# Two expert stages of a graph-and-expert network: scaled rows added to the residual in DRAM, the last two slots added by one-hot products

## The edit

A result row is scaled by its gate when it leaves PSUM: a third chain of one-hot products brings each place's gate, in three bf16 parts, to `slot_gate`, and in `L1_ffn` ScalarE scales the down bias likewise. The graph stages store `resid` to `acc_rows` in DRAM as its tiles are done. The scatters of slots 0 to 26 add to the rows in DRAM: all to `acc_rows` in `L1_ffn`, one after another; in `L2_ffn` those of odd slots to `other_rows`, which is zeroed in the first stage. After slot 26 SyncE loads the sums into `resid` (in `L2_ffn` also `other_sums`, which GpSimd adds). The rows of slots 27 and 28 stay on the chip: they are split into `late_hi` and `late_lo`, and TensorE adds them to the tiles by one-hot products, which VectorE adds to `resid` from PSUM. The sums over the attention weights of `L2_gnn` are moved from the end to the beginning of `L1_ffn`, and a part of them to ScalarE and GpSimd. Spare places are written to one block of 128 rows instead of one of their own per slot.

```diff
+LATE = 2
+STORED = SLOTS - LATE
...
-        y_rows = nc.dram_tensor("y_rows", [2 * NP + SLOTS * P, D], F32).ap()
+        acc_rows = nc.dram_tensor("acc_rows", [NP + P, D], F32).ap()
+        other_rows = nc.dram_tensor("other_rows", [NP + P, D], F32).ap()
...
+        def attention_hi(a):
+            a.wait_ge(ms.y_ready, mb["L1_ffn"]["y_ready"] + SLOTS)
             for kb in range(KD):
-                vstep(v, v.tensor_scalar(rep_hi[:, kb, :], ones[:], attn_w[:, 1, kb:kb + 1], None, ALU.mult))
+                ins = a.activation(rep_hi[:, kb, :], ones[:], ACT.Copy, scale=attn_w[:, 1, kb:kb + 1])
...
+        def load_sums(q, x, rows, to, parity):
+            begun = mb[x]
+            q.wait_ge(ml[x].y_stored[parity], begun["stored"][parity] + 16 * ((STORED + 1 - parity) // 2))
+            for c, (t0, w_) in enumerate(GROUPS):
+                q.dma_start(to[:, t0:t0 + w_, :], rows[t0 * P:(t0 + w_) * P, :].rearrange("(t p) n -> p t n", p=P)).then_inc(
+                    y_loaded[c], 16)
+
         def load_results(q, x):
...
+            q.wait_ge(ml[x].acc_stored, ACC_SET + mb[x]["acc_stored"] + 16 * TILES)
+            if x == "L1_ffn":
+                q.wait_ge(ml[x].y_stored[1], mb[x]["stored"][1] + 16 * (STORED // 2))
+            else:
+                load_sums(q, x, other_rows, other_sums, 1)
+            load_sums(q, x, acc_rows, resid, 0)
+
+        def store_resid(q, x):
+
+            for r in range(TILES):
+                q.wait_ge(gs.mixed_taken, gb[x]["mixed_taken"] + r + 1)
+                q.dma_start(acc_rows[r * P:(r + 1) * P, :], resid[:, r, :]).then_inc(ms.acc_stored, 16)
...
             ins.then_inc(s.mapped, 1)
+            pe.wait_ge(s.hot_ready, begun["hot_ready"] + 3)
+            for i in range(2 * TILES):
+                ins = pe.matmul(psum[:, 7, 0:3 * SLOTS], place_hot[:, i, :],
+                                gate_vals[:, i, :, :].rearrange("p c k -> p (c k)"), start=i == 0, stop=i == 2 * TILES - 1)
+            ins.then_inc(s.mapped, 1)
...
             down_(SLOTS - 1)
+
+            def late(t, i, stop):
+                hot = late_hot[x][:, i, t, :]
+                o = psum[:, LATE_BANKS[t % len(LATE_BANKS)], 0:D]
+                pe.matmul(o, hot, late_hi[x][:, i, :], start=i == 0, stop=False)
+                return pe.matmul(o, hot, late_lo[x][:, i, :], start=False, stop=stop)
+
+            ahead = len(LATE_BANKS)
+            pe.wait_ge(s.h_kept, begun["h_kept"] + SLOTS * NH_)
+            pe.wait_ge(s.late_hot, begun["late_hot"] + LATE)
+            pe.wait_ge(s.split_step, begun["split_step"] + SPLIT_STEPS["late_lo0"])
+            for t in range(ahead):
+                late(t, 0, False)
+            pe.wait_ge(s.split_step, begun["split_step"] + SPLIT_STEPS["late_lo1"])
+            for t in range(TILES):
+                if t >= ahead:
+                    pe.wait_ge(s.y_kept, begun["y_kept"] + SLOTS + t - ahead + 1)
+                    late(t, 0, False)
+                late(t, 1, True).then_inc(s.y_ready, 1)
             if x == "L2_ffn":
-                pe.wait_ge(s.h_kept, begun["h_kept"] + SLOTS * NH_)
+                pe.wait_ge(s.y_kept, begun["y_kept"] + SLOTS + ahead + 1)
                 gram_tensor(pe, "L3a")
...
+            def scale_bias(k, parity, half):
...
+                a.activation(bias_down[parity][:], bias_down[parity][:], ACT.Copy,
+                             scale=slot_gate[:, k:k + 1] if isinstance(k, int) else slot_gate[:, bass.ds(k, 1)]).then_inc(
+                    s.down_bias_scaled, 1)
...
+            for i in range(LATE):
+                a.wait_ge(s.y_kept, begun["y_kept"] + STORED + i + 1)
+                a.copy(late_hi[x][:, i, :], slot_y[:, (STORED + i) % 2, :]).then_inc(s.split_step, 1)
+            if x == "L1_ffn":
+                attention_hi(a)
             weights_hi(a, NEXT[x])
...
+            v.wait_ge(s.split_step, begun["split_step"] + SPLIT_STEPS["gate_parts"])
+            for c in range(3):
+                ins = v.tensor_tensor(gate_vals[:, :, c, :], slot_hot[:], each(gate_parts[:, c], SLOTS), ALU.mult)
+            ins.then_inc(s.hot_ready, 1)
...
             def keep_y(k, parity, half):
...
+                    ins = v.scalar_tensor_tensor(slot_y[:, parity, :], psum[:, 5, 0:D], by, bias_down[parity][:],
+                                                 ALU.mult, ALU.add)
                 else:
-                    ins = v.tensor_copy(slot_y[:, parity, :], psum[:, 5, 0:D])
+                    ins = v.tensor_scalar(slot_y[:, parity, :], psum[:, 5, 0:D], by, None, ALU.mult)
...
+            def late_places():
...
+                    v.scalar_tensor_tensor(late_hot[x][:, i],
+                                           place_row[:].rearrange("p (o j) -> p o j", o=1).to_broadcast([P, TILES, P]), float(P),
+                                           at.rearrange("p (t o) -> p t o", o=1).to_broadcast([P, TILES, P]),
+                                           ALU.add, ALU.is_equal).then_inc(s.late_hot, 1)
...
+            late_rest(0)
             keep_y(SLOTS - 1, 0, (SLOTS - 1) // 2)
-            if x == "L1_ffn":
-                attention_weights(v)
-            weights_lo(v, NEXT[x])
+            late_rest(1)
+            for c, (t0, w_) in enumerate(GROUPS):
+                v.wait_ge(y_loaded[c], begun["y_loaded"] + y_loads[x])
+                if x == "L2_ffn":
+                    v.wait_ge(s.late_hot, begun["late_hot"] + LATE + c + 1)
+                for t in range(t0, t0 + w_):
+                    v.wait_ge(s.y_ready, begun["y_ready"] + SLOTS + t + 1)
+                    v.tensor_tensor(resid[:, t, :], psum[:, LATE_BANKS[t % len(LATE_BANKS)], 0:D], resid[:, t, :],
+                                    ALU.add).then_inc(s.y_kept, 1)
+                    if t > 0:
+                        v.wait_ge(s.y_kept, begun["y_kept"] + SLOTS + t)
+                        row_stats(v, t - 1)
+                    if t == len(LATE_BANKS):
+                        if x == "L1_ffn":
+                            attention_lo(v)
+                        weights_lo(v, NEXT[x])
+            v.wait_ge(s.y_kept, begun["y_kept"] + SLOTS + TILES)
+            row_stats(v, TILES - 1)
             if x == "L2_ffn":
                 gram_lo(v, "L3a")
...
             def store(k, parity):
-                p.indirect_dma_start(y_rows, bass.IndirectOffsetOnAxis(target_row[:, k:k + 1], 0),
-                                     slot_y[:, parity, :], None).then_inc(s.y_stored[parity], 16)
+                if k == 0:
+                    p.wait_ge(s.acc_stored, ACC_SET + begun["acc_stored"] + 16 * TILES)
+                elif x == "L1_ffn":
+                    p.wait_ge(s.y_stored[1 - parity], begun["stored"][1 - parity] + 16 * ((k - 1) // 2 + 1))
+                p.indirect_dma_start(other_rows if x == "L2_ffn" and parity else acc_rows, bass.IndirectOffsetOnAxis(target_row[:, k:k + 1], 0),
+                                     slot_y[:, parity, :], None, compute_op=ALU.add).then_inc(s.y_stored[parity], 16)
...
+                for c, (t0, w_) in enumerate(GROUPS):
+                    p.wait_ge(y_loaded[c], begun["y_loaded"] + y_loads[x])
+                    p.tensor_tensor(resid[:, t0:t0 + w_, :], resid[:, t0:t0 + w_, :], other_sums[:, t0:t0 + w_, :],
+                                    ALU.add).then_inc(s.late_hot, 1)
...
                     after = NEXT[x]
+                    load_results(sp, x)
                     sp.wait_ge(ml[x].y_ready, mb[x]["y_ready"] + SLOTS)
                     load_weights(sp, after)
-                    load_results(sp, x)
+                    sp.wait_ge(ml[x].y_ready, mb[x]["y_ready"] + SLOTS + TILES)
```

More of the change, by code:

```diff
@@ L116, in build @@
         expert_pick = keep("expert_pick", [P, E])
-        gate = keep("gate", [P, TILES, 2])
+        gate = keep("gate", [P, 2, TILES])
+        slot_gate = keep("slot_gate", [P, SLOTS])
+        spare_lane = keep("spare_lane", [P, 1])
+        attn_w = keep("attn_w", [P, 2, KD])
         rank_down = keep("rank_down", [P, TILES, E])
@@ L259, in build @@
         bias_rest = m7("bias_rest", [P, 1024 + D])
+        other_sums = m7("other_sums", [P, TILES, D])
         assert m9.at <= m.at and m7.at <= shared_at + 4 * E * 4096
@@ L262, in build @@
         up_lo_of = {"L1_ffn": (w_up_lo, w_up_lo), "L2_ffn": (w_up_lo, w_up_lo2)}
+        m10 = Area(m_at + 4 * TILES * D)
+        attn_raw = m10("attn_raw", [P, 2, KD, D])
+        a_row = m10("a_row", [P, D])
+        assert m10.at <= m2.at
+        a_prod = Area(m_at + 4 * 2 * 2048)("a_prod", [P, 2, KD, D], BF16)
+        late_hot, late_hi, late_lo, late_at = {}, {}, {}, {}
+        for layer, where in (("L1_ffn", m_at), ("L2_ffn", shared_at + 4 * E * 3072)):
+            m11 = Area(where)
+            late_hot[layer] = m11(f"{layer}_late_hot", [P, LATE, TILES, P], F32R)
+            late_hi[layer] = m11(f"{layer}_late_hi", [P, LATE, D], F32R)
+            late_lo[layer] = m11(f"{layer}_late_lo", [P, LATE, D], F32R)
```

(148 more changed lines are left out.)

54 lines of the change are left out of this document (25 added, 29 removed).

## The program it belongs to

```python
x = x + _L0_gnn_ref(_layernorm(x), adj, ...)
x = x + _L0_ffn_ref(_layernorm(x), ...)
x = x + _L1_gnn_ref(_layernorm(x), adj, ...)
x = x + _L1_ffn_ref(_layernorm(x), Wr, br, W1, b1, W2, b2)
x = x + _L2_gnn_ref(_layernorm(x), adj, ...)
x = x + _L2_ffn_ref(_layernorm(x), Wg, Wgu, bgu, Wd, bd)
x = x + _L3_gnn_ref(_layernorm(x), adj, ...)
x = x + _L3_ffn_ref(_layernorm(x), ...)

def _L1_ffn_ref(t, Wr, br, W1, b1, W2, b2):       # D, F, E, K = 256, 1024, 8, 2
    gates = softmax(t @ Wr + br)
    top_vals, top_idx = top_k(gates, K); top_vals = top_vals / top_vals.sum(-1)
    combine = einsum('tk,tke->te', top_vals, one_hot(top_idx, E))
    for e in range(E):
        out = out + combine[:, e:e + 1] * (relu(t @ W1[e] + b1[e]) @ W2[e] + b2[e])

def _L2_ffn_ref(x, Wg, Wgu, bgu, Wd, bd):         # 512 hidden, 8 experts, top 2
    topw, topi = top_k(x @ Wg, 2); comb = scatter(softmax(topw), topi)
    g, u = split(einsum('nd,edh->enh', x, Wgu) + bgu)
    out = einsum('end,ne->nd', einsum('enh,ehd->end', silu(g) * u, Wd) + bd, comb)
```

## The kernel as it stood

| | us |
|---|---|
| median of 3 runs (range) | 1292.91 (1292.48 to 1294.66) |
| the profiled execution: own time / span | 1294.92 / 1293.2 |
| busy: PE / DVE / ACT / POOL | 1089.7 / 822.6 / 560.8 / 418.7 |
| shares of the chain that ended last: PE / issue / DVE / DMA / POOL | 60% / 17% / 10% / 5% / 4% |

### One profiled run, no edit

The page is one execution under the profiler, slowest core; times in us unless marked ns, Lnnn a source line. Parts: engine busy times, 40 slices in busy tenths (PEclk is TensorE's granted clock), DMA queues, the critical chain, the costliest instruction groups (busy, mean ns, idle before and its releaser), DMA issues.

```text
span 1293.2 us, 20096 instructions
## 1 busy us (share of the span) xinstructions
PE 1089.7 (84%) x6480; PEld 953.2 (74%) x6481; DVE 822.6 (64%) x1799; ACT 560.8 (43%) x911; POOL 418.7 (32%) x341
## 2 busy tenths in 40 slices
PE   5669997499999936895699997499989995888998
PEld 4548997388888835895477775489978984778886
DVE  7875565588888857775666664745554676554443
ACT  1123333177777724661465653433342343443110
POOL 2041331256777614523133332022302333061011
PEclk9969998599999976895799999799999997889999
DMA  8402833734444450607011112422114212041000
GB/s 303 161 12 94 328 110 94 252 110 134 128 132 134 133 163 20 260 7 244 25 47 43 49 41 68 140 68 87 35 65 171 73 35 102 1 123 32 25 33 29
DMA packets 63385, 132.94 MB, mean 103 GB/s; under 512 B 9638, under 2 KB 40508, under 8 KB 62548
## 3 DMA queue, kind: packets, MB, share of 16 engines
q1 hardware_dynamic: 47444, 90.49, 20.6%
q0 software_dynamic: 13024, 38.66, 9.9%
q10 hardware_dynamic: 2848, 2.88, 0.6%
HBM read 110.18 MB, written 21.83 MB: 102 GB/s over the span
## 4 chain that ended last, share of the span: by engine, by line
PE 60%; issue 17%; DVE 10%; DMA 5%; POOL 4%; ACT 2%; SPq 1%; POOLq 0%; DVEq 0%; ACTq 0%
PE psum L573 14%; PE psum L575 13%; PE psum L574 13%; PE psum L1553 7%; PE psum L752 3%; POOL probs L1070 3%; PE psum L1536 3%; PE psum L1177 2%; DVE normed L597 1%; PE psum L1514 1%; DMA x_rows<-normed 1%; PE psum L1529 1%; PE psum L1467 1%; POOL sorted_rows L2440 1%; PE psum L624 1%
## 5 line engine op out<-in xcount | busy, mean ns | idle before, releaser
L1070 POOL TENSOR_TENSOR probs<-probs,adj_rows 128x1354 f32<-128x1354 f32 x33 | 96.0, 2909 | 253.6 <-ACT probs L833 253.6
L970 DVE TENSOR_TENSOR pt_lo<-psum,pt_hi 128x512 fp32r<-128x512 f32 x132 | 81.0, 640 | 140.3 <-ACT pt_hi L863 140.2
L1778 DVE TENSOR_TENSOR w_up_lo<-expert_w,w_up_hi 128x1024 fp32r<-128x1024 f32 x116 | 140.3, 1225 | 42.1 <-ACT w_up_hi L1606 34.6
L573 PE MATMUL psum<-values_hi,pt_hi 128*128 128x256 f32 x484 | 141.9, 293 | 14.1 <-DVE pt_lo L970 14.0
L863 ACT CAST pt_hi<-psum 128x512 fp32r<-128x512 f32 x132 | 68.1, 551 | 183.3 <-PE psum L752 177.4
L1606 ACT CAST w_up_hi<-expert_w 128x1024 fp32r x116 | 121.4, 1048 | 47.0 <-DVE target_row L1768 27.0
L575 PE MATMUL psum<-values_hi,pt_lo 128*128 128x256 f32 x484 | 137.1, 283 | 0.0
L574 PE MATMUL psum<-values_lo,pt_hi 128*128 128x256 f32 x484 | 136.6, 282 | 0.0
L1553 PE MATMUL psum<-expert_w,ht_rest 128*128 x464 | 109.8, 379 | 0.8 <-ACT ht_rest L1637 0.8
L1886 POOL DMA_INDIRECT y_rows<-slot_y,target_row x58 | 57.3, 988 | 161.7 <-DVE slot_y L1817 113.7
L573 PE MATMUL psum<-w_up_hi,xt_hi 128*128 128x512 f32 x232 | 104.1, 449 | 0.8 <-issue 0.5
(11 more groups left out here) (409 smaller groups left out, 2939.4 us busy)
## 6 DMA issues: line engine op xcount, KB each, us to landing
adj_rows<-in_adj SPq DMA_DIRECT2D x30, 677.0 KB, 4.8
expert_w<-in_L_ffn_W SPq DMA_DIRECT2D x16, 1024.0 KB, 11.0
expert_w<-in_L_ffn_Wgu SPq DMA_DIRECT2D x8, 1024.0 KB, 9.1
adj_t_rows<-in_adj_t SPq DMA_DIRECT2D x10, 677.0 KB, 8.3
gathered<-y_rows SPq DMA_DIRECT2D x8, 512.0 KB, 5.7
expert_w<-in_L_ffn_Wd SPq DMA_DIRECT2D x8, 512.0 KB, 11.4
routed_raw<-in_f_routed_out SPq DMA_DIRECT2D x4, 1024.0 KB, 9.5
mask_dram<-mask_bias SPq DMA_DIRECT2D x10, 338.5 KB, 5.8
```

Of the source, the lines that this page charges most:

```text
L573: eng.matmul(o, lhs[0], rhs[0], start=start, stop=False)
L970: v.tensor_tensor(pt_lo[:, n_ % NPT, 0:w_ * P], psum[:, turn_bank(x, n_), 0:w_ * P], pt_hi[:, n_ % NPT, 0:w_ * P].bitcast(F32), ALU.subtra ...
L1070: ins = p.tensor_tensor(probs[:, r % NPROB, 0:N], probs[:, r % NPROB, 0:N], adj_rows[:, r % NADJ, :], ALU.mult)
L1778: v.tensor_tensor(up_lo_of[x][parity][:, :, cols], up_w[:, e, :, cols].rearrange("p o k n -> p (o k) n"), up_hi_of[x][parity][:, :, cols]. ...
```

## Forecast, written ahead of the run

TensorE was taken to bound both expert stages until the last slot's row block, then a serial tail of some 24 us each. Terms: 12 + 9 - 4 = 17 us saved, so 1276 us, between 1266 and 1287.

## On the chip

The kernel needs nearly the same time, 0.47% more.

The changed kernel takes 1297.66 us (median of 20 runs, 1291.17 to 1301.79), the kernel before, run beside it, 1290.88 (20 runs, 1285.71 to 1295.06): ratio 1.0047, 95% interval 1.0032 to 1.0062. It is slower, by about 6 us. Among the 20 runs of the changed kernel, those of 1298.9 us and above had a mean granted clock of 0.919 to 0.924, those up to 1296.4 us one of 0.924 to 0.928.

What follows compares the result with a forecast made beforehand.

Steps and rivals of the forecast that it cites:

- The first tail: End of first expert stage: scatter and loads leave the serial tail, about 12 us remain of some 24, 12 saved.
- The second tail: End of second expert stage: GpSimd first adds the other sum, about 5.5 us; some 14 to 15 us remain, 9 saved.
- Two us were to be lost at the start of each stage: Three more gate products of 0.78 us before the first slot, 22 more matmuls, competing stores and loads: 2 us per stage.
- the other additions "should hide under TensorE": Remaining added work, ScalarE's bias scaling included, hides under TensorE; no time put for it in the sum.
- An accumulating store may be much slower than a plain one: First stage's serial stores: at 8.5 us each, 27 add about 50 us, kernel about 1325; chance of slower 0.06.

## Review

### Why the prediction was wrong

It forecast 1276 us, 17 us less, as 12 + 9 saved at the ends of the two expert stages, less 2 us at the start of each. 1297.66 was measured, against 1290.88 before. A tail is here the time from the last slot's row block (its result rows, taken from PSUM) to the statistics of the next norm.

- **The first tail was to fall to about 12 us, 12 us saved: right.** From the last row block to the last statistics it took 24.4 us before and 10.6 after: 13.8 saved.
- **The second tail was to fall to 14 or 15 us, 9 us saved: nearly right.** 23.2 became 15.7, 7.5 saved. GpSimd's three additions took 6.7 us, where 5.5 was put. They began only 1.6 us after the last row block: the last store's issue took 2.9 us and it landed 5.2 us after it began, so the loads of the sums, which were to be over by then, went out at 804.82, 2.7 us before that block, and took 4.1 us. The last statistics ended 12.1 us after the block (23.1 before), but their merge began 3.5 us after that, as VectorE takes the split of the Gram weights, which waits for ScalarE, ahead of it.
- **Two us were to be lost at the start of each stage: too much.** From the store of normalized rows to the first row block the first stage took 41.2 us before and 41.0 after, the second 41.0 and 38.8. In the second the last two gate products and the 22 matmuls stand on the chain with 1.6 and 1.8 us, but where the wait for the first gather stood before: from the landing of the normalized rows to the first turning of rows it took 11.6 us before and 12.0 after. Those rows landed 12.3 us after their store began, in place of 13.7. And TensorE's granted clock, 0.50 (1.2 GHz) under the first up products in both, rose to 1.00 (2.4 GHz) some 3 us after the first of them, in place of 5.5; TensorE had just run the 22 products, where before it had idled 5.3 us. That the one follows from the other is not shown.
- **That the other additions "should hide under TensorE": this step failed.** The accumulating store was priced as a transfer only, never as time on GpSimd. Its issue there took 1.59 us where the plain one took 0.99. In the second stage GpSimd's program puts the store of one slot, which has to wait for its row block, ahead of the gather for a later slot, whose buffer has been free since the beginning of the same step. Before, that gather was in time by about 0.9 us: one was issued at 688.54 and needed at 692.26, with 2.8 us the median from issue to landing in this stage. The 0.6 us pushed its issue behind the start of VectorE's weight split, where it took 1.93 us in place of 0.97, and TensorE waited for it in every second slot. First to last row block took 179.2 us in place of 160.5: 18.7 us, which nearly cancels both tails in the traces.
- **The main cause is the order on GpSimd together with the longer issue, and it is shown from both sides.** With the gather issued ahead of the store, and everything else as changed, first to last row block of that stage took 158.9 us and the kernel 1275.96, 0.9877 of the kernel before (0.9844 to 0.9910), against 1295.14 for the changed kernel beside it. With plain stores in the second stage (its sums left out) this took 160.9 us. With plain stores and a fill of 0.57 us on GpSimd behind each it took 179.3 us and the kernel 1295.96, so the loss needs no accumulating transfer at all.
- **That the kernel with the gather ahead takes the time that had been forecast is in part luck.** In its trace, 18.3 us shorter than the one of before, the two tails saved 21 us, as forecast, but the starts, put at 4 us lost, gained 2, the second stage's slots gained 2, and the first stage's slots and the stretches outside the two stages, put at nothing, lost 3 and 4.
- **"An accumulating store may be much slower than a plain one": the right operation, looked for in the wrong place.** The prediction feared the landing, in the first stage, where the stores run one after another, and put a plain one at 2.4 to 7.2 us, which is a row of scatters and loads together; the scatters alone took 2.4 to 5.7, 2.5 at the median. An accumulating one took 3.8 to 3.9 us there, in slots of about 7, and GpSimd still paused over 1 us before each store. The first stage's slots grew by 2.7 us, from 196.6 to 199.3; 1.7 of it lie in the last slot's down products, at a lower clock (below), and the rest was not followed. What counted was the issue, in the second stage, where the slots are shorter.
- **Why the gather's issue takes twice as long is read from the traces, not isolated by a run: VectorE's operation beside it.** In the changed kernel a gather that began 0.15 us after `w_up_lo` took 1.93 us, one that began 0.62 before it took 0.99, and with the fill in place of accumulation the pair is 1.98 and 0.97. The long ones end 0.84 to 0.87 us after that operation does. The reading holds for the gathers of rows and of biases beside the slots of both expert stages, in all six traces: 226 began while VectorE ran a weight split with both inputs in SBUF, and 222 of them took 1.08 to 1.99 us (the other four began within 0.1 us of its start or end); 300 began under an operation with an input in PSUM and 106 with VectorE idle, and all of these took 0.94 to 1.02. The Trainium skill, "SBUF — State Buffer", section "SBUF: two separate sides", says that VectorE and GpSimd share a pair of ports, that the one which starts first holds it for the whole instruction, and that a VectorE operation with two inputs in SBUF takes part in this only against a GpSimd operation that reads SBUF. By that rule, if the gather counts as one (it reads its row numbers from SBUF), its issue would be pushed behind the operation, and the trace agrees (1.93 against 0.97 us); that the split is held up when the gather is first does not show (1.24 us with the gather 0.01 us ahead of it, 1.23 otherwise). The same section says that GpSimd cannot write a DMA's descriptors during an operation of VectorE in a 2-port mode, and that a `tensor_tensor`, as the split is, did not stall a DMA in a probe; for the indirect gathers here the measurement differs, and it decides.
- **Left open.** The medians of the changed kernel lie 7 and 4 us above those of the kernel before, its two traces 1.0 us above and 0.2 below the trace of before; where the other 4 to 6 us lie was not traced.

### What to carry to other kernels

A DMA that GpSimd issues costs time in GpSimd's program (here 0.99 us, and 1.59 where it accumulates), and what stands behind it goes later by as much: in the second stage the gather always followed 0.30 us after the store's issue, though its buffer had long been free. So before making a store heavier, find what is issued behind it, when that is needed, and by how much it was in time. Put the operation that could go now (a gather into a free buffer) ahead of the one that must wait for a result; here that order was worth 19 us (1295.14 to 1275.96), and with it the change made the kernel faster. An engine that is busy for a third of the span (GpSimd 35%) can still hold up the one that is the bound, so "hidden" has to be read from the slack of each thing that it feeds, not from its share.

### What the runs showed of the hardware

- An indirect store of 128 rows of 1 KB that adds in DRAM took GpSimd 1.59 to 1.65 us to issue and landed 3.8 us after it began; a plain one took 0.97 to 1.01 us and landed in 2.4 to 2.5 us at the median.
- A fill of 0.57 us on GpSimd became 1.4 us per pair of slots (18.4 us over 13 pairs), as it moved the gather's issue under a VectorE operation with two inputs in SBUF, where the issue took twice as long (1.98 us in place of 0.97). Under VectorE operations with an input in PSUM 300 gathers took 0.94 to 1.00 us to issue. The last accumulating store, beside two wide comparisons of VectorE, took 2.90 us to issue and landed after 5.2.
- In the first stage of the changed kernel the granted clock under the last slot's down products was 0.50 from 466 to 468 us, the level of 1.2 GHz, 0.55 in the next and 1.00 again from 469; before, it stayed at 1.00, the level of 2.4 GHz, in the same place. From the first of these products to the kept row block it took 5.1 us in place of 3.4. TensorE had waited for the last split about as long in both (2.40 and 2.38 us), so this wait alone does not tell why, and it was not followed.
